# Spatial keys shifted ahead of a weight's rounding, row sums without the identity, bias rows added to each other, last tile stored in halves

**Trace summary.** The page is one execution under the profiler, slowest core; times in us unless marked ns, Lnnn a source line. Parts: engine busy times, 40 slices in busy tenths (PEclk is TensorE's granted clock), DMA queues, the critical chain, the costliest instruction groups (busy, mean ns, idle before and its releaser), DMA issues. The chain is left out here.

```text
span 335.7 us, 6455 instructions
## 1 busy us (share of the span) xinstructions
PE 320.8 (96%) x2219; PEld 273.9 (82%) x2219; DVE 225.1 (67%) x426; ACT 196.7 (59%) x467; POOL 192.2 (57%) x169
## 2 busy tenths in 40 slices
PE   7999998998999999999979799999999999999996
PEld 7889886788766899977879578878899767999884
DVE  4899988758696613586596585065438888999700
ACT  3898989146994434243368993466727783575300
POOL 4778615144991572700255996384677981689900
PEclk9999999999999999999999999999999999999999
DMA  7980490039995171000048999044243551100000
GB/s 234 347 305 0 104 282 2 2 117 321 389 327 134 33 181 42 28 2 0 0 128 248 369 386 341 9 146 139 71 136 111 196 173 69 33 2 0 3 31 31
DMA packets 25842, 45.93 MB, mean 137 GB/s; under 512 B 3794, under 2 KB 3794, under 8 KB 25810
## 3 DMA queue, kind: packets, MB, share of 16 engines
q1 hardware_dynamic: 25522, 45.47, 41.5%
q10 hardware_dynamic: 288, 0.05, 0.1%
HBM read 44.99 MB, written 0.52 MB: 136 GB/s over the span
## 5 line engine op out<-in xcount | busy, mean ns | idle before, releaser
L2111 POOL TENSOR_TENSOR wl<-wraw,wh 128x512 fp32r<-128x512 f32 x120 | 162.1, 1351 | 60.8 <-ACT wh L1810 51.5
L1810 ACT ACTIVATE wh<-wraw 128x512 fp32r<-128x512 f32 (+1 forms) x136 | 78.4, 629 | 18.2 <-PE bank L570 6.9
L579 PE MATMUL bank<-XT,wh 128*128 128x256 f32 x208 | 51.8, 287 | 1.1 <-DVE wl L1256 1.1
L579 PE MATMUL bank<-XT,wl 128*128 128x256 f32 x208 | 51.0, 283 | 0.0
L579 PEld LDWEIGHTS bank<-XT,wh 128*128 128x128 f32 x208 | 39.8, 191 | 2.7 <-DVE wl L1256 1.3
L579 PEld LDWEIGHTS bank<-XT,wl 128*128 128x128 f32 x208 | 39.8, 191 | 0.0
L2101 POOL TENSOR_TENSOR rstd<-ve,half 128x1 f32<-128x1 f32 x14 | 8.3, 595 | 45.3 <-DVE ve L1206 42.0
L1869 ACT ACTIVATE PR<-bank,nmax 128x256 f32<-128x256 f32 (+1 forms) x64 | 28.8, 466 | 5.9 <-DVE nmax L1384 3.0
L586 PE MATMUL bank<-XT,wh 128*128 128x256 f32 x208 | 28.7, 283 | 0.0
L586 PEld LDWEIGHTS bank<-XT,wh 128*128 128x128 f32 x208 | 26.6, 192 | 0.0
L566 PE MATMUL bank<-wh,XT 128*128 128x512 f32 x56 | 22.9, 409 | 0.6 <-POOL wl L2111 0.6
(11 more groups left out here) (322 smaller groups left out, 715.3 us busy)
## 6 DMA issues: line engine op xcount, KB each, us to landing
wraw<-in_weights SPq DMA_DIRECT2D x88, 256.0 KB, 6.3
wraw<-in_sp_w SPq DMA_DIRECT2D x28, 256.0 KB, 4.5
wraw<-in_ffn_w SPq DMA_DIRECT2D x24, 256.0 KB, 6.1
wraw<-in_tm_w SPq DMA_DIRECT2D x16, 256.0 KB, 6.6
rslot<-in_rows SPq DMA_DIRECT2D x9, 256.0 KB, 6.8
X<-in_x SPq DMA_DIRECT2D x2, 256.0 KB, 3.2
router_w<-in_routers SPq DMA_DIRECT2D x1, 512.0 KB
out<-ZN SPq DMA_DIRECT2D x2, 256.0 KB, 2.0
```

What stands on the lines that cost most here:

```text
L579: mm(ps[:, f * N:(f + 1) * N], part[:, token(2 * (j % 2) + f)], src[0][:, c, :], start=begin, stop=False, skip_group_check=True)
L1810: s.activation(parts(k)[0], raw(k, choice), ACT.Copy, scale=scale).then_inc(high_done, 1)
L2111: g.tensor_tensor(lo, raw(k, choice), hi.bitcast(F32), ALU.subtract).then_inc(low_done[0], 1)
```

**Starting point.**

| what | value |
|---|---|
| median of 3 runs | 336.93 us (336.2 to 337.07) |
| profiled execution, its own time | 337.46 us |
| its span | 335.7 us, 6,455 instructions |
| granted TensorE clock, mean | 0.999 |
| PE busy | 320.8 us (96%) |
| PEld, DVE, ACT, POOL busy | 273.9, 225.1, 196.7, 192.2 us |

**Computes.**

```python
# layer 0: x = x + graph convolution + linear attention
#   adjacency: 1 where an edge joins two tokens, either way, and 1 more on the diagonal
#   deg = row sums; the table is scaled by deg ** -0.5 on both sides
#   both branches end in a bias row (gnn, mix_p)
xn = _layernorm(x, axis=-1)
x = x + _L0_gnn_ref(xn, edge_index, ...) + _L0_mix_ref(xn[None], ...)[0]
x = x + _L0_ffn_ref(_layernorm(x, axis=-1)[None], ...)[0]      # routed attention
xn = _layernorm(x, axis=-1)
x = x + _L1_gnn_ref(xn, ...) + _L1_mix_ref(xn[None], ...)[0]
x = x + _L1_ffn_ref(_layernorm(x, axis=-1)[None], ...)[0]

# inside _L1_ffn_ref: spatial attention by a routed expert, then the others
qkv = jnp.einsum('btd,bed->bte', xn, W) + in_b[idx][:, None, :]
q, k, v = jnp.split(qkv, 3, axis=-1)
q = q.reshape(B, T, H, HD) * HD ** (-0.5)
att = jax.nn.softmax(jnp.einsum('bthd,bshd->bhts', q, k), axis=-1)
o = jnp.einsum('bhts,bshd->bthd', att, v).reshape(B, T, D)
# then temporal and cross attention, and at the end
x = x + (gelu(h2 @ mlp_w1.T + mlp_b1) @ mlp_w2.T + mlp_b2)
```

**Patch.** The spatial keys are shifted before `tm_q` is rounded. The last quarter of the low part of `sp_v` goes from GpSimd to VectorE. The row sums are taken before the identity is added, and 1 is added to them; the identity is added to the table after that. The two bias rows are added to each other before the wait for the one-hot tables, and their sum to both tiles of `X`. The last tile of the output is added and stored in two halves of 256 columns.

```diff
                                                         ("sp_q", (3,)),
-                                                        ("sp_k", range(DC))) for c in cs]
+                                                        ("sp_k", range(DC)), ("sp_v", (3,))) for c in cs]
...
-            for t in range(NT):
-                sp.wait_ge(out_ready, t + 1)
-                sp.dma_start(out[t * P:(t + 1) * P, :], ZN[:, t, :]).then_inc(out_stored, 16)
-            sp.wait_ge(out_stored, 16 * NT)
+            sp.wait_ge(out_ready, 1)
+            sp.dma_start(out[0:P, :], ZN[:, 0, :]).then_inc(out_stored, 16)
+            for i in range(2):
+                sp.wait_ge(out_ready, 2 + i)
+                sp.dma_start(out[P:2 * P, i * N:(i + 1) * N], ZN[:, 1, i * N:(i + 1) * N]).then_inc(out_stored, 16)
+            sp.wait_ge(out_stored, 16 * 3)
...
             stored(dve, "cntT")
+            link(v.tensor_reduce(deg[:, :], adj[:, :, :], AX.X, ALU.add))
+            v.tensor_scalar(deg[:, :], deg[:, :], 1.0, None, ALU.add).then_inc(deg_ready, 1)
             for t in range(NT):
                 last = v.tensor_tensor(adj[:, t, token(t)], adj[:, t, token(t)], ident[:, :], ALU.add)
             link(last)
-            v.tensor_reduce(deg[:, :], adj[:, :, :], AX.X, ALU.add).then_inc(deg_ready, 1)
             dve.wait_ge(dinv_ready, 1)
...
-            dve.wait_ge(biases_added, 2 * NT)
+            dve.wait_ge(biases_added, 1 + NT)
...
                 low_of(XT2, chunks(xtf, j), j, 3 + j).then_inc(split_low, 1)
+            weight_low("sp_v")
             dve.wait_ge(scol_loaded, 16)
...
-            for t in range(NT):
-                job = f"down.{t}"
-                filled(dve, job)
-                v.tensor_tensor(ZN[:, t, :], bank(job)[:, :], X[:, t, :], ALU.add).then_inc(out_ready, 1)
+            filled(dve, "down.0")
+            v.tensor_tensor(ZN[:, 0, :], bank("down.0")[:, :], X[:, 0, :], ALU.add).then_inc(out_ready, 1)
+            filled(dve, "down.1")
+            for i in range(2):
+                cs = slice(i * N, (i + 1) * N)
+                v.tensor_tensor(ZN[:, 1, cs], bank("down.1")[:, cs], X[:, 1, cs], ALU.add).then_inc(out_ready, 1)
...
             query_high("sp", lambda c: scol[:, c:c + 1])
-            weight_high("tm_q")
             act.wait_ge(key_bias, 1)
             key_high("sp", lambda c: scol[:, DC + c:DC + c + 1])
+            weight_high("tm_q")
             weight_high("tm_k")
...
             weight_low("mix_p")
-            pool.wait_ge(hots_plain, len(PLAIN_ORDER))
-            for i, name in enumerate(("gnn", "mix_p")):
+            for name in ("gnn", "mix_p"):
                 slot = BIAS_ROWS.index(name)
                 pool.wait_ge(row_loaded[slot % ROWS], 16 * (slot // ROWS + 1))
-                for t in range(NT):
-                    g.tensor_tensor(X[:, t, :], X[:, t, :], row(name), ALU.add).then_inc(biases_added, 1)
-                    pool.wait_ge(biases_added, NT * i + t + 1)
+            g.tensor_tensor(row("mix_p"), row("mix_p"), row("gnn"), ALU.add).then_inc(biases_added, 1)
+            pool.wait_ge(biases_added, 1)
+            pool.wait_ge(hots_plain, len(PLAIN_ORDER))
+            for t in range(NT):
+                g.tensor_tensor(X[:, t, :], X[:, t, :], row("mix_p"), ALU.add).then_inc(biases_added, 1)
+                pool.wait_ge(biases_added, t + 2)
```

**Predicted.** TensorE, busy 96% of the span, was taken as the bound; 1.7 (spatial keys) + 0.85 (degrees) + 0.2 (end) = 2.75 us off 336.93 gave 334.2 us, 8 times in 10 between 333.1 and 335.9.

**After the run.** Change in run time: -0.43%.

The changed kernel took 336.25 us (median of 22 runs, 334.55 to 338.58) beside 337.34 us for the kernel before on the same chips (22 runs, 335.66 to 340.31). The ratio is 0.9957, 95% interval 0.9936 to 0.9978: about 1.5 us faster (0.0043 x 337.34), between 0.7 and 2.2 us; the two medians by themselves differ by 1.09 us. 2.75 us were forecast.

The account below looks back on a forecast made before the run.

Parts of the forecast that it names:

- Spatial keys: Before the first spatial scores: earlier key shift and VectorE's last sp_v low part save 1.7 of TensorE's 0.62 plus 1.52 us waits.
- strongest way to the other side: Spatial attention: later tm_q rounding delays first exponentials, TensorE returns all 2.1 us, one-hot tables disturbed; 337.5 us, no separate chance.
- Degrees: Row sums, power and scaling before the scaled table: chain over 1 us shorter, TensorE's whole 0.85 us wait goes, gain carries on.
- The end: Add and store behind the last matmul: halves overlap, but the second still pays a whole store; 0.2 us saved.

**Why the prediction was wrong.**

The direction was right; 2.75 us were forecast and about 1.5 measured (ratio 0.9957, interval 0.9936 to 0.9978). Compared only among executions with a mean granted clock of 0.993 or more, the change is worth 1.67 us, and 1.52 us among those below. The term that failed is that of the spatial keys: an earlier start of TensorE on the first scores was counted as time saved to the end.

**Spatial keys: 1.7 us forecast, between about 0.5 and 1.0 measured. This is the main cause of the shortfall.** The forecast took TensorE's waits ahead of the first scores (0.62 us for the last low part of `sp_v` and 1.52 us for the keys) and let most of them be saved for good. The waits did go, all but 0.37 us: the first scores came 17.55 us behind the first product with the spatial weight that the router picks before, and 15.79 us after, 1.76 us sooner. But the heads are taken in pairs, and the scores of the third pair need a PSUM bank that an exponential on ScalarE must have read. Before, TensorE got there 5.47 us behind its first scores without waiting for one; in the changed kernel it took 6.62 us, with a wait of 0.86 us for an exponential in it. So 1.15 of the 1.76 us were given back, and 0.61 us were left, which is just as much as ScalarE's first exponential came sooner (19.51 to 18.90 us behind that first product). The same shows in every kernel traced, which are these two and five variants of the change: a wait of 0.79 to 0.86 us for an exponential ahead of the third pair in the four that shift the keys early, none in the three that shift them late, and the third pair 3.5 us behind the first exponential in all seven. In time, the shift of the keys and of `sp_v`'s last low part alone, on the kernel before, is worth 0.64 us (0.45 among executions of low mean clock), and on top of the rest of the change 0.99 us (0.87); the rest without it is worth 0.65 to 0.68 us.

**What sets the first exponential stays open: scores, ScalarE's roundings and the transfers for them stand close together there.** Moving the keys ahead of the rounding of `tm_q` takes no work from ScalarE: it was busy 15.8 us of the 20.3 us from its first routed rounding to the first exponential before, and 15.1 of 19.7 after. The move can fill ScalarE's waits, of which 0.38 and 0.71 us were for quarters of `tm_q` before. The changed order added a wait of 1.47 us, for a scaling of the key bias that VectorE does behind the last low part of `sp_v`; the forecast, with the keys shifted by about 185, had no term for it. With that scaling put first, that wait was gone and the first exponential stood at 18.46 us instead of 18.90, with ScalarE waiting 0.42 us for `tm_k` to land. With three quarters of the `tm_k` rounding left out it stood at 18.42 us, held by that landing (0.41 us). Both gains are smaller than the 0.6 us by which traces of one order differ. With the rounding left out and the keys behind `tm_q` again, the first exponential stood at 19.31 us, held for 1.01 us by the late scores, and the kernel took 337.75 us where the one with early keys took 335.68. So these three stand within about 1 us of each other; which of them holds ScalarE differs from kernel to kernel.

The prediction had named late exponentials, with all of the gain given back, as its strongest way to the other side, and priced only 0.4 us of it into its sum.

**Degrees: right in the mechanism.** Row sums without the identity and two GpSimd adds instead of four were to take all of TensorE's 0.85 us wait for the scaled table. The wait is gone, and the product starts 1.26 us earlier (55.77 against 57.03), 0.37 of which is a difference that the two executions had before. In time, this part, the bias rows and the end together are worth 0.65 to 0.68 us on the kernel before, and 1.03 to 1.07 us on top of the shifted keys, where 1.05 were forecast. VectorE's two identity adds fell from 1.24 to 0.49 us, since GpSimd is through with its adds by then.

**The end: right.** From the start of TensorE's last matmul to the end of the span it is 3.64 us before (332.06 to 335.7) and 3.47 us after (331.73 to 335.2), 0.17 us less where 0.2 were forecast.

**What the single pair of traces hides.** In the traced execution of the changed kernel the granted clock fell to 0.50 for about 7 us during the second router, and a lead of 1.65 us over the kernel before became a lag of 0.29. The traces of all five variants show the fall as well, for about 7 us in one and about 3 us in four; only the traced execution of the kernel before ran at full clock there. Where the fall was short and came behind the router's product (with the keys late again and less rounding), 1.20 us of a lead of 1.62 us reached the routed weight, so the lead of the degrees carries on for the most part, as forecast. That the change makes the clock fall is not shown: of the kernel before, 8 of 29 executions have a mean clock below 0.993, and 10 of 19 in a second series, of the changed kernel 10 of 22, and those are about 2 us longer for either kernel. Whether its fewer waits make the fall more frequent stays open; the shares vary too much from series to series to tell.

**What to carry to other kernels.**

Before counting a wait of the bounding engine as saved, look for the next place where it needs the other engine, and ask what sets the time there: an order that serves TensorE sooner, on an engine with little slack of its own, can move the wait instead of removing it. A quick test is to measure the next meeting point from both engines' events: here the third pair of scores stood 3.5 us behind ScalarE's first exponential in every kernel, while its distance from TensorE's own first scores grew from 5.5 to more than 6.3 us as soon as these came early. Take more than one trace before explaining a few tenths of a microsecond, since traces of one order differed by 0.6 us here; compare two traces by the lead at each stage, and check the granted clock of every stage before explaining a loss.

**What the runs showed of the hardware.**

A scaling of 128x4 values on VectorE took 0.16 us when GpSimd was idle (before, at 179.90 us, with GpSimd starting at 180.12) and 1.26 us when it started behind a GpSimd subtraction of 128x512: at 183.50 us in the changed kernel, and at 179.50 in the kernel that scales the key bias first, where GpSimd had started at 179.39. VectorE's own subtraction of 128x512 for `sp_v` took 1.68 us in the changed kernel and 0.69 us in the kernel that has only the shifted keys and this subtraction moved, at nearly the same time (181.90 and 182.00 us). The Trainium skill, "SBUF — State Buffer", section "SBUF: two separate sides", says that VectorE, in a two-port mode or with two inputs in SBUF, and GpSimd take turns by an exclusive lock held for a whole instruction. The lengths of these rows agree: a tiny operation that starts behind a large neighbour takes about as long as what is left of it (a GpSimd subtraction measured 1.35 us on average); that the scaling runs in a two-port mode is not seen in a row. A small operation that others wait for is thus best put where GpSimd is idle.
